# Later stores of the scores and a later wait for x by rows in a two-layer graph kernel

**Profiler page.** The page is one execution under the profiler, slowest core; times in us unless marked ns, Lnnn a source line. Parts: engine busy times, 40 slices in busy tenths (PEclk is TensorE's granted clock), DMA queues, the critical chain, the costliest instruction groups (busy, mean ns, idle before and its releaser), DMA issues. The chain is left out here.

```text
span 1506.6 us, 19201 instructions
## 1 busy us (share of the span) xinstructions
PE 1351.4 (90%) x6272; PEld 934.8 (62%) x6272; DVE 1310.6 (87%) x1235; ACT 1105.3 (73%) x1058; POOL 512.7 (34%) x340
## 2 busy tenths in 40 slices
PE   6999999728999999999999999999997486599997
PEld 5655555414666666666666666666665365478886
DVE  4888888745999999999999999999996389978896
ACT  5988899447887887887878878878674365656774
POOL 0000000013555556556556556456554044020100
PEclk9999999958999999999999999999999799899999
DMA  8777777292555555555555555554231533489994
GB/s 299 266 274 269 278 263 273 98 354 75 176 174 167 175 168 158 185 168 163 177 164 173 173 158 186 169 163 132 91 91 51 186 105 128 169 311 353 358 370 168
DMA packets 71891, 295.93 MB, mean 196 GB/s; under 512 B 8812, under 2 KB 14444, under 8 KB 53916
## 3 DMA queue, kind: packets, MB, share of 16 engines
q1 hardware_dynamic: 68108, 288.41, 56.8%
q10 hardware_dynamic: 3696, 6.46, 1.2%
HBM read 288.38 MB, written 6.46 MB: 196 GB/s over the span
## 5 line engine op out<-in xcount | busy, mean ns | idle before, releaser
L693 POOL TENSOR_TENSOR p_weighted_low<-p_weighted,p_weighted_high 128x640 fp32r<-128x640 f32 x256 | 406.5, 1588 | 364.4 <-ACT p_weighted_high L799 364.4
L799 ACT CAST p_weighted_high<-p_weighted 128x1536 fp32r<-128x1536 f32 x256 | 378.4, 1478 | 157.1 <-DVE p_weighted L971 141.8
L971 DVE TENSOR_TENSOR p_weighted<-p_ps_look,p_adj_t 128x1536 f32<-128x1536 f32 x256 | 447.4, 1748 | 21.0 <-PE p_ps_look L1132 19.4
L979 DVE TENSOR_TENSOR p_weighted_low<-p_weighted,p_weighted_high 128x896 fp32r<-128x896 f32 x256 | 337.4, 1318 | 0.5 <-ACT p_weighted_high L799 0.5
L1143 PE MATMUL p_ps_gathered<-p_weighted_high,x_high 128*128 128x512 f32 x768 | 242.4, 417 | 0.0
L1143 PE MATMUL p_ps_gathered<-p_weighted_low,x_high 128*128 128x512 f32 x768 | 226.5, 396 | 0.9 <-POOL p_weighted_low L693 0.5
L1143 PE MATMUL p_ps_gathered<-p_weighted_high,x_low 128*128 128x512 f32 x768 | 227.2, 397 | 0.0
L322 DVE TENSOR_TENSOR p_low<-p_adj_t,p_high 128x2048 fp32r<-128x2048 f32 x64 | 146.4, 2287 | 34.8 <-PE p_ps_masks L405 32.2
L1143 PEld LDWEIGHTS p_ps_gathered<-p_weighted_high,x_high 128*128 128x128 f32 x768 | 134.2, 188 | 60.7 <-issue 29.3
L1143 PEld LDWEIGHTS p_ps_gathered<-p_weighted_low,x_high 128*128 128x128 f32 x768 | 144.6, 188 | 38.1 <-DVE p_weighted_low L979 1.5
L1143 PEld LDWEIGHTS p_ps_gathered<-p_weighted_high,x_low 128*128 128x128 f32 x768 | 144.8, 188 | 34.0
(11 more groups left out here) (147 smaller groups left out, 1816.9 us busy)
## 6 DMA issues: line engine op xcount, KB each, us to landing
p_adj_t<-in_adj_c SPq DMA_DIRECT2D x138, 1024.0 KB, 5.2
p_stage<-in_adj SPq DMA_DIRECT2D x128, 512.0 KB, 3.8
p_adj_t<-in_adj_c SPq DMA_DIRECT2D x108, 512.0 KB, 3.6
p_diag<-in_diag_row ACTq DMA_DIRECT2D x8, 256.0 KB, 4.1
p_x_cols<-in_x_cols SPq DMA_DIRECT2D x1, 2048.0 KB, 7.8
neighbour_sums<-p_sums ACTq DMA_DIRECT2D x8, 256.0 KB, 3.7
edge_support<-p_support_t ACTq DMA_DIRECT2D x8, 256.0 KB, 2.4
p_inputs<-neighbour_sums SPq DMA_DIRECT2D x8, 256.0 KB, 2.9
```

The lines of the kernel that those rows point to most:

```text
L693: nc.gpsimd.tensor_tensor(columns(weighted_low, m)[:, 0:POOL_COLUMNS], columns(weighted, m)[:, 0:POOL_COLUMNS], columns(weighted_high, m)[ ...
L799: nc.scalar.copy(weighted_high[:, m % LEAD], weighted[:, m % WEIGHTED]).then_inc(high_ready, 1)
L971: nc.vector.tensor_tensor(weighted[:, m % WEIGHTED], ps_look[:], adj_t[:, i % ADJ, k].unsqueeze(1).broadcast_to([P, HEADS, CHUNK]), ALU.mu ...
L979: nc.vector.tensor_tensor(columns(weighted_low, m)[:, POOL_COLUMNS:], columns(weighted, m)[:, POOL_COLUMNS:], columns(weighted_high, m)[:, ...
```

**Timings so far.**

| what | value |
|---|---|
| time, median of 3 runs | 1510.32 us (1508.49 to 1510.69) |
| the profiled execution's own time | 1508.47 us |
| its span | 1506.6 us |
| granted TensorE clock, mean | 0.963 |
| TensorE busy | 1351.4 us (90%) |
| VectorE busy | 1310.6 us (87%) |
| ScalarE busy | 1105.3 us (73%) |
| GpSimd busy | 512.7 us (34%) |
| loading x by rows in the chain of work that ended last | 1% |

**Reference program.**

```python
def _gru_cell(x, hstate, Wih, Whh, bih, bhh):
    gi = x @ Wih.T + bih
    gh = hstate @ Whh.T + bhh
    ir, iz, inn = jnp.split(gi, 3, axis=1)
    hr, hz, hn = jnp.split(gh, 3, axis=1)
    r = jax.nn.sigmoid(ir + hr)
    z = jax.nn.sigmoid(iz + hz)
    n = jnp.tanh(inn + r * hn)
    return (1.0 - z) * n + z * hstate

def _gat_head(h, node_adj, edge_adj, W, a):
    hW = h @ W
    hp = (node_adj > 0).astype(hW.dtype) @ hW
    hm = (node_adj < 0).astype(hW.dtype) @ hW
    e_plus = jax.nn.leaky_relu(jnp.concatenate([hp, hm], axis=1) @ a, ALPHA)[:, 0]
    e_minus = jax.nn.leaky_relu(jnp.concatenate([hm, hp], axis=1) @ a, ALPHA)[:, 0]
    att = jnp.where(edge_adj > 0, e_plus[None, :], NEG_INF)
    att = jnp.where(edge_adj < 0, e_minus[None, :], att)
    att = jax.nn.softmax(att, axis=1)
    return att * edge_adj @ hW
...
    # the first layer; de and dn are the diagonals, the *_norm matrices have none
    node_support = node_adj_norm @ h
    edge_output = _gru_cell(node_support, h, edge_Wih, edge_Whh, edge_bih, edge_bhh)
    edge_support = _gat_head(h, node_adj_norm, edge_adj_norm, gat_W[0], gat_a[0])
    ...
    edge_support = edge_support / HEADS
    node_output = _gru_cell(edge_support, h, node_Wih, node_Whh, node_bih, node_bhh)
    return de[:, None] * edge_output + dn[:, None] * node_output
...
    x = _layernorm(x + first_layer(x, adj, ...), axis=-1)
    x = _layernorm(x + relu(normalised(adj + I) @ (x @ W.T)), axis=-1)
```

**Patch.** In the first stage the store of a chunk's scores, which stood in ScalarE's program behind the store of its sums in group 7 of the next chunk, moves to group 1 of the chunk after that; the store of the sums, and the load of the diagonal behind it, move from group 7 to group 6. In the update stage VectorE's wait for `x` by rows moves from ahead of the weights' residual to ahead of the first chunk that mixes.

```diff
-            def store(c, half, last):
+            def store_sums(c, half, last):
                 act.wait_ge(sums_ready, c + 1)
                 act.dma_start(dram["sums"][:, bass.ds(c * CHUNK, CHUNK)], sums[:, half]) \
                    .then_inc(out_sums[half], 16)
+                if not last:
+                    load_diag(c + 2, half)
+
+            def store_scores(c, half):
                 act.wait_ge(scores_ready, c + 1)
                 act.dma_start(dram["scores"][:, bass.ds(c * CHUNK, CHUNK)], scores[:, half]) \
                    .then_inc(out_scores[half], 16)
-                if not last:
-                    load_diag(c + 2, half)
-
-            def chunk(c, half, former, last):
+
+            def chunk(c, half, former, stored, last):
...
+                    if stored and g == 1:
+                        store_scores(c - 2, half)
                     if former and g == 5:
                         raw_scores(c - 1, 1 - half)
-                    if former and g == 7:
-                        store(c - 1, 1 - half, last)
+                    if former and g == 6:
+                        store_sums(c - 1, 1 - half, last)
...
-            chunk(CHUNKS - 2, 0, True, False)
-            chunk(CHUNKS - 1, 1, True, True)
+            chunk(CHUNKS - 2, 0, True, True, False)
+            chunk(CHUNKS - 1, 1, True, True, True)
+            store_scores(CHUNKS - 2, 0)
             raw_scores(CHUNKS - 1, 1)
-            store(CHUNKS - 1, 1, True)
+            store_sums(CHUNKS - 1, 1, True)
+            store_scores(CHUNKS - 1, 1)
...
-            dve.wait_ge(in_x_rows, 16)
             dve.wait_ge(w_high_ready, 1)
             nc.vector.tensor_tensor(w_low[:], w[:], w_high[:].bitcast(F32), ALU.subtract) \
               .then_inc(w_low_ready, 1)
...
             cells(0, 0, False, False, False)
             cells(1, 1, True, False, False)
+            dve.wait_ge(in_x_rows, 16)
             with dve.Fori(1, CHUNKS // 2 - 1) as i:
```

More of the change, by code:

```diff
@@ L227, in _ @@
                 nc.scalar.copy(x_high[:, part], x_rows[:, part]).then_inc(x_high_ready, 1)
[L228 to L231, removed]
+            chunk(0, 0, False, False, False)
+            chunk(1, 1, True, False, False)
+            chunk(2, 0, True, True, False)
+            chunk(3, 1, True, True, False)
             with act.Fori(2, CHUNKS // 2 - 1) as i:
-                chunk(2 * i, 0, True, False)
-                chunk(2 * i + 1, 1, True, False)
-            chunk(CHUNKS - 2, 0, True, False)
-            chunk(CHUNKS - 1, 1, True, True)
+                chunk(2 * i, 0, True, True, False)
+                chunk(2 * i + 1, 1, True, True, False)
+            chunk(CHUNKS - 2, 0, True, True, False)
+            chunk(CHUNKS - 1, 1, True, True, True)
+            store_scores(CHUNKS - 2, 0)
             raw_scores(CHUNKS - 1, 1)
-            store(CHUNKS - 1, 1, True)
+            store_sums(CHUNKS - 1, 1, True)
+            store_scores(CHUNKS - 1, 1)
             for half in range(2):
```

**Estimate beforehand.** The prediction took TensorE and VectorE's 33 us period to bound the first stage and a serial chain of cells to follow the first gates; gains of 0.3 and 4.1 us gave 1505.9 us, between 1501.5 and 1509.

**After the run.** The kernel needs nearly the same time, 0.31% less.

| | before | after |
|---|---|---|
| time, median of 15 runs each | 1508.77 us (1507.04 to 1512.36) | 1504.22 us (1500.63 to 1507.94) |
| ratio, 95% interval | 1 | 0.9969 (0.9959 to 0.998) |
| span of the profiled execution | 1506.6 us | 1504.1 us |
| granted TensorE clock, mean | 0.963 | 0.966 |

The kernel is 4.55 us faster by the medians; by the interval it is between 3.0 us (0.0020 of 1508.77) and 6.2 us (0.0041). The two profiled executions lie 2.5 us apart; that is one pair, and the runs of one kernel scatter by 5 to 7 us.

What follows compares the result with a forecast made beforehand.

Steps and rivals of the forecast that it cites:

- ScalarE's 17.4 us of waits for scores: First stage: ScalarE's idle time at chunk ends moves to another wait; the stage gains 0 to 2.6 us, taken as 0.3.
- The allowance of up to 2.6 us: First stage: VectorE's subtraction waited at most 2.6 us for ScalarE's rounded tiles, the upper end of the stage's gain.
- The bound on the gain: Start of update stage: residual starts 7.2 us earlier, but ScalarE first casts chunk 1's inputs, so first gates gain 4.1 us.
- The term that was off: Start of update stage: ScalarE's first gates start at about 1188.65 instead of 1192.75, 4.1 us earlier.
- The strongest way to a slower time: TensorE pauses for chunk 1, its clock falls, early cells lose over 4.1 us; with ScalarE's new first-stage waits 1514 us; slower 0.06.
- the serial chain of cells: Update stage: the cells behind the first gates run serially and hand the 4.1 us on to the final stage.
- the sum of 4.4 us: Whole kernel: the gains of 0.3 us in the first stage and 4.1 us at the first gates together.
- its main term: Start of update stage: the 4.1 us by which ScalarE's first gates were to start earlier.

**Why the prediction was right about the cause and off in one term.**

**The cause of the gain.** The kernel is faster because VectorE's wait for x no longer holds the weights' residual. It was forecast that of the two parts only the wait for x by rows would count: VectorE's residual of the weights waited 8.26 us for data that it doesn't read, and TensorE's first gates waited for the residual. This is shown. With that wait moved alone the kernel took 1503.82 us against 1510.01 before, a ratio of 0.9966 (0.9953 to 0.9979), and the full change gave 0.9969 (0.9959 to 0.998). With the stores moved alone it took 1509.96 us, a ratio of 1.0004.

**The first stage.** It was forecast that ScalarE's 17.4 us of waits for scores would turn into other waits and gain 0.3 us, since TensorE and VectorE keep a period of 33 us. They did: 12.9 us of waits for `adj` and 8.2 us for TensorE's scores stand in their place, VectorE's idle time before its subtraction is 34.7 us against 34.8, and with the stores moved alone the period is 32.96 us against 32.97. The allowance of up to 2.6 us, VectorE's idle time put down to ScalarE, was empty: in the kernel after, that time is put down to TensorE's masks. Where two events end a wait nearly together, as here 0.1 us apart, the profile names one of them, and taking that one away leaves the other.

**The bound on the gain.** It was forecast that of the 7.2 us by which the residual starts earlier only 4.1 would come through, because ScalarE's program casts the inputs of chunk 1 before it takes the first gates, and these inputs land behind x. The mechanism is shown. In the kernel after, ScalarE idled 10.65 us for these inputs and took the gates directly behind the cast, and with the load of x issued behind them the first gates came 21.7 us after ScalarE's last copy in the second stage instead of 25.0. VectorE's program has the same order: its residual of chunk 1's inputs (1190.11 us, 1.76 us long) stood ahead of its work on the first gates, which ScalarE had ready at 1191.82. So taking the gates earlier on ScalarE alone would have met that residual; this is read from the program and one trace, and no run tried it.

**The term that was off.** Counted from ScalarE's last copy in the second stage, the first gates came 28.07 us later before and 25.04 us later after: 3.0 us gained, not 4.1. The forecast took the landing of chunk 1's inputs over from the trace before, and it moved. Their cast began 22.50 us after that copy before (22.57 with the stores moved alone) and 23.66 us after it in both kernels with the wait moved. These 1.2 us account for the shortfall of 1.1. The 3.0 us themselves rest on one profile of the kernel before: with the stores moved alone, where the wait stands as before, TensorE's clock rose later and the first gates came 29.40 us after that copy, so that against this profile the gain is 4.4 us.

**The clock.** The strongest way to a slower time that was named did set in: TensorE, started earlier, paused 3.45 us ahead of its sums for chunk 1, and its granted clock fell to 0.50 there, where before it had stayed at 1.00. With the wait moved alone it paused 3.17 us, and the clock fell to 0.50 too. By these profiles the loss was small beside the gain. ScalarE's first gates of chunk 1 came 34.4 us after the second stage's last copy against 36.5 before, so 2.1 of the 3.0 us were left, and VectorE's first mix 46.9 against 49.5, a lead of 2.6.

**What reached the end.** It was forecast that the serial chain of cells hands the lead on to the last stage. Through six of the eight chunks the profiles show it: the lead is 2.6 us at VectorE's first mix and 2.8 at its sixth (100.2 against 103.0 us after that copy). Then one longer chunk takes half of it: the seventh mix follows the sixth by 11.9 us in the kernel after and by 10.5 in the one before. When VectorE first splits a tile of `adj` for the last stage, the kernel after is 1.4 us ahead of the one before (114.1 against 115.5 us after that copy), and the kernel with only the wait moved 1.8 us, but against the kernel with only the stores moved these leads are 3.5 and 3.9 us. Both kernels with one part moved have one such longer interval too (11.8 us where its neighbours are 11.1), the kernel before has none, and what makes it stays open. From that copy to the end of the span the profiled executions took 341.9 us before and 343.5 with the stores moved alone, against 339.2 after and 338.0 with the wait moved alone. The size is carried by the timed runs, 4.55 us with an interval of 3.0 to 6.2. That the sum of 4.4 us comes so near to it is partly luck: its main term measured 3.0 us against one profile and 4.4 against another, and how much of it arrives at the end no profile says to 1 us.

**What to carry to other kernels.**

A semaphore wait belongs ahead of the first instruction that reads the data, not ahead of the block that uses it later; look in an engine's program for waits whose data the next instruction doesn't touch. What such a wait costs is bounded by the next wait behind it: here 7.4 us came free and 3.0 arrived at the first gates, since another engine's program order stood on data loaded behind the same transfer. An engine's idle time is worth nothing where the engines next to it set the pace: 17.4 us of ScalarE's waits turned into other waits here without a change in the stage's period.

**What the runs showed of the hardware that was not expected.**

The inputs of chunk 1 landed later in the kernels in which TensorE had started beside the transfers: the last of their three loads, issued at 1181.77 before and 1182.03 after, ended ScalarE's wait at 1187.18 and 1188.60, 5.4 and 6.6 us after the issue. The two kernels with the wait moved show it, the two with the wait kept don't. The load of x ahead of them took 10.2 us from issue to landing before as after. What lengthens the loads behind it was not tried and stays open.

Loads issued on one queue waited for the ones ahead. With x ahead, the cast of chunk 1's inputs began 22.5 to 23.7 us after ScalarE's last copy in the second stage, with x behind them 15.9 us after it. Part of this stands at the issue: SyncE took 5.53 us to issue the first load behind x (from 1175.98 us), and 0.43 us for the same load ahead of x. The Trainium skill, "DMA: Bandwidth & Descriptors", section "Queues, rings and completion order", says that each DMA engine consumes descriptors in the order of its ring; the trace agrees, with these 15.9 against 23.7 us.

The granted clock rose at different times after the same kind of start. With the wait kept, TensorE's first sums ran on average at a clock of 1.00 from 1190 to 1194 us in the kernel before and at 0.58 in the kernel with the stores moved alone, and there the first gates came 29.4 us after the second stage's last copy instead of 28.07. Differences of 1 us between two profiles can come from that alone.
